# A per-head loop with a block of turns at each tile's end becomes a pipeline of 24 turns a tile

**Trace summary.** The page is one execution under the profiler, slowest core; times in us unless marked ns, Lnnn a source line. Parts: engine busy times, 40 slices in busy tenths (PEclk is TensorE's granted clock), DMA queues, the critical chain, the costliest instruction groups (busy, mean ns, idle before and its releaser), DMA issues.

```text
span 14838.4 us, 105882 instructions
## 1 busy us (share of the span) xinstructions
PE 6656.0 (45%) x26176; PEld 5474.4 (37%) x26176; DVE 5409.1 (36%) x24009; ACT 3876.0 (26%) x13697; POOL 8070.6 (54%) x8208
## 2 busy tenths in 40 slices
PE   3444444444444444444444444444444444444444
PEld 2333333333333333333333333333333333333333
DVE  3333333433334333333333333333333333333333
ACT  2222222222222222222222222222222222222222
POOL 5555555555555555555555555555555555555554
PEclk6766667666676666776667766666666676777667
DMA  2222222222222222222222222222222222222222
GB/s 81 73 69 79 72 76 74 69 79 70 74 75 70 78 70 74 74 72 77 71 73 75 73 75 73 71 76 73 75 72 72 77 73 75 73 70 78 73 74 63
DMA packets 425671, 1091.55 MB, mean 74 GB/s; under 512 B 143104, under 2 KB 162688, under 8 KB 425216
## 3 DMA queue, kind: packets, MB, share of 16 engines
q0 software_dynamic: 393216, 1074.27, 25.0%
q1 hardware_dynamic: 32000, 13.45, 0.3%
HBM read 1082.99 MB, written 4.19 MB: 73 GB/s over the span
## 4 chain that ended last, share of the span: by engine, by line
another core or an unknown queue 50%; DVE 25%; PE 17%; issue 5%; ACT 3%; DVEq 0%; POOL 0%; ACTq 0%; POOLq 0%
PE ps_kv L812 9%; PE ps_sim L812 4%; DVE is_cand L491 2%; DVE is_cand L494 2%; DVE best_u L451 2%; DVE row_idx L498 2%; DVE hid_e L570 1%; DVE best_u L441 1%; DVE left L439 1%; PE ps_acc L812 1%; DVE best L448 1%; ACT diag L744 1%; DVE best L432 1%; PE ps_at L812 1%
## 5 line engine op out<-in xcount | busy, mean ns | idle before, releaser
L369 POOL DMA_INDIRECT rows<-in_table_dram,row_idx x8192 | 8066.7, 985 | 6706.2 <-PE ps_kv L812 4214.7
L812 PE MATMUL ps_kv<-rows,diag 128*128 128x256 f32 x16384 | 4651.6, 443 | 40.3 <-ACT diag L744 40.3
L812 PEld LDWEIGHTS ps_kv<-rows,diag 128*128 128x128 f32 x16384 | 3643.4, 231 | 665.6 <-ACT diag L744 41.0
L744 ACT ACTIVATE diag<-ident,row_w 128x128 f32<-128x128 f32 x8192 | 2550.1, 390 | 0.0
L510 DVE TENSOR_TENSOR at_sm<-ps_at,causal 128x128 f32<-128x128 f32 x512 | 149.2, 292 | 6318.4 <-remote 5269.0
L925 PE MATMUL ps_at<-ident,at_pn 128*128 128x128 f32 x512 | 179.7, 351 | 3822.9 <-DVE at_pn L517 3695.3
L925 PEld LDWEIGHTS ps_at<-ident,at_pn 128*128 128x128 f32 x512 | 80.4, 157 | 3920.9 <-DVE at_pn L517 3779.1
L759 ACT ACTIVATE at_p<-at_sm,at_negmax 128x128 f32<-128x128 f32 x512 | 205.5, 401 | 4566.0 <-DVE at_negmax L511 4307.5
L812 PE MATMUL ps_acc<-wo_sb,at_oT_sb 128*128 128x128 f32 x1024 | 325.7, 410 | 2294.2 <-issue 1660.8
L812 PEld LDWEIGHTS ps_acc<-wo_sb,at_oT_sb 128*128 128x128 f32 x1024 | 203.0, 248 | 2397.8 <-issue 1688.9
L768 ACT COPY at_oT_sb<-ps_at 128x128 f32<-128x128 f32 x512 | 136.2, 266 | 2469.8 <-remote 1535.0
(11 more groups left out here) (147 smaller groups left out, 8473.4 us busy)
## 6 DMA issues: line engine op xcount, KB each, us to landing
rows<-in_table_dram,row_idx POOLq DMA_INDIRECT x8192
x_in<-in_x_dram SPq DMA_DIRECT2D x64, 64.0 KB, 1.7
out_dram<-out_sb SPq DMA_DIRECT2D x64, 64.0 KB, 1.6
adj_in<-in_adj_dram SPq DMA_DIRECT2D x64, 32.0 KB, 1.8
wq_pk_sb<-in_wq_pk_dram SPq DMA_DIRECT2D x1, 512.0 KB, 4.4
keys_sb<-in_keysT_dram SPq DMA_DIRECT2D x2, 256.0 KB, 5.6
wq_sb<-in_wq_dram SPq DMA_DIRECT2D x1, 512.0 KB, 6.5
wo_sb<-in_wo_dram SPq DMA_DIRECT2D x1, 512.0 KB, 7.5
```

The lines of the kernel that those rows point to most:

```text
L369: pool.indirect_dma_start(out=rows[:, slot, j, :], out_offset=None, in_=table, in_offset=bass.IndirectOffsetOnAxis(ap=row_idx[:, t.p, h, j ...
L744: ins = A.activation(diag[:, b, j, :], ident[:, :], ACT.Copy, scale=row_w[:, t.p, h, j:j + 1])
L812: return T.matmul(out, lhsT, rhs, start=start, stop=stop)
```

**Timings so far.**

| what | value |
|---|---|
| time, median of 3 executions (10847.61 to 10853.98) | 10850.04 us |
| span of the profiled execution | 14838.4 us |
| POOL busy / share of the span | 8070.6 us / 54% |
| PE busy / DVE busy / ACT busy | 6656.0 / 5409.1 / 3876.0 us |
| chain that ended last: another core or an unknown queue / DVE / PE | 50% / 25% / 17% |
| software DMA queue, share of 16 engines | 25.0% |
| granted PE clock, mean | 0.693 |

**Task.**

```python
# x (128, 64, 128) f32, adj (128, 64, 64) int32; H = 8 heads, 128 x 128 product keys, top 16
x = x + graph_attention(layernorm(x), adj, W, a)
xn = layernorm(x)
q = (xn @ Wq).reshape(b, n, 8, 128) * 128 ** -0.5
s, i = top_k(einsum(xn @ Wq_pk, pk_keys), 16)            # for each of two sides and 8 heads
score = s[0][..., :, None] + s[1][..., None, :]          # 16 x 16 pairs
index = i[0][..., :, None] + 128 * i[1][..., None, :]
best, at = top_k(score, 16); ind = take(index, at) + head * 16384
k = sum(softmax(best) * keys_table[ind]); v = sum(softmax(best) * values_table[ind])
x = x + causal_attention(q, k, v) @ Wo
x = x + message_passing(layernorm(x), adj, W_msg, W_upd, bias)
x = x + routed_gelu_ffn(layernorm(x), wr, br, w1, b1, w2, b2)
```

**Patch.**

- Each tile is 24 turns, one per row group (5, 6 or 5 of a head's 16 rows). Behind the weighing of a group comes at most one hop of an attention for a pair of heads, one stage of the next tile's front and choice, and one of the last tile's tail. The block of turns is gone.
- Attention is done for two heads at a time: transposes, scores, softmax and products each cover both. `Wo` is applied in one accumulation of eight matmuls at turn 4 of the next tile.
- The choice is made for four heads at a time. The candidates are split into nine blocks so that the first 20 contain all that the first 8 places can be. Scores and indices of the pairs lie in PSUM (`ps_pair`); each index has 2^15 times its place added, and the index of a chosen place is the smallest absolute difference from 2^15 times that place: one subtraction and one reduction for each half of the places, over 20 candidates for the first half and 54 for the second.
- The gathers are the same in number, size and slots. GpSimd now waits for a choice once in four heads.
- Before the first gather the first four heads are chosen, where it was two. The load of the inputs of the tile after next waits for the front's last use of them.

```diff
-BLOCKS = ((0, 1, 16), (1, 1, 8), (2, 2, 5), (4, 4, 3), (8, 8, 1))
+BLOCKS = ((0, 1, 0, 8), (1, 1, 0, 4), (2, 2, 0, 2), (4, 4, 0, 1),
+          (0, 1, 8, 8), (1, 1, 4, 4), (2, 2, 2, 3), (4, 4, 1, 2), (8, 8, 0, 1))
+CAND = sum(ni * nj for _, ni, _, nj in BLOCKS)          # 54
+NEAR = sum(ni * nj for _, ni, _, nj in BLOCKS[:4])      # 20
...
+        T_NORM0, T_PROJECT, T_EDGES, T_SOFTMAX, T_MIX, T_NORM1, T_QUERIES = 1, 2, 3, 4, 5, 6, 7
+        T_WO, T_NORM2, T_MESSAGES, T_SUMS, T_NORM3, T_HIDDEN, T_OUT = 4, 9, 10, 11, 12, 13, 15
+        T_SIMS = (8, 9, 14, 15)
+        T_MORE_QUERIES = (12, 13)
+        T_KEYS = (8, 10, 16, 18)
+        T_PAIRS = (12, 20)
...
 # GpSimd, for head h of tile t
-                    pool.wait_ge(choice_ready, t.n * 4 + h // 2 + 1)
-                    pool.wait_ge(kv_done, heads_before(t) + h + 1)
+                    if h % QUAD == 0:
+                        pool.wait_ge(choice_ready, t.n * 2 + h // QUAD + 1)
+                    pool.wait_ge(kv_done, t.n * H + h + 1)
...
 # VectorE
-                then(V.tensor_copy(top_f[:, :], top_u[:, :, :].rearrange("p e k -> p (e k)")))
-                then(V.tensor_tensor(is_cand[:, :, :], cand_pos[:, :].unsqueeze(1).to_broadcast([P, 2 * TOPK, CAND]),
-                                     top_f[:, :].unsqueeze(2).to_broadcast([P, 2 * TOPK, CAND]), ALU.is_equal))
-                own_i = is_cand[:, :, :].rearrange("p (e k) c -> p e k c", e=2)
-                then(V.tensor_tensor(own_i, own_i, pair_i[:, :, :].unsqueeze(2).to_broadcast([P, 2, TOPK, CAND]),
-                                     ALU.mult))
-                    mark(V.tensor_reduce(row_idx[:, t.p, hs, :].rearrange("p e k -> p (e k)"), is_cand[:, :, :],
-                                         AX.X, ALU.add))
+            def pair_rows(t, d, half):
+                ks = slice(half * 8, half * 8 + 8)
+                n = (NEAR, CAND)[half]
+                settle()
+                then(V.tensor_tensor(
+                    apart[:, :, :, 0:n], ps_pair[:, QUAD:2 * QUAD, 0:n].unsqueeze(2).to_broadcast([P, QUAD, 8, n]),
+                    top_place[:, :, ks].unsqueeze(3).to_broadcast([P, QUAD, 8, n]), ALU.subtract))
+                mark(V.tensor_reduce(row_f[:, :, ks], apart[:, :, :, 0:n], AX.X, ALU.min, apply_absolute_value=True))
...
 # TensorE
-                for m in range(1, H + 1):
-                    now = head_at(t, nt, m)
-                    if m >= 2:
-                        project(t, m - 2)
-                    if nt and m % 2 == 1:
-                        similarities(nt, m // 2)
-                    turn_k(t, m - 1)
-                    if now:
-                        weigh_rows(*now, 0)
-                    scores(t, m - 1)
...
-                project(t, H - 1)
-                turns(t, nt.next() if start else None)
+            def step(prev, t, nxt):
+                for turn in range(TURNS):
+                    h, group = divmod(turn, NG)
+                    weigh(t, h, group)
+                    of, k, part = pair_at(prev, t, turn)
+                    if of:
+                        if part == 0: turn_k(of, k, first=prev is None and k == 0)
+                        if part == 1: scores(of, k)
+                        if part == 2: turn_p(of, k)
+                        if part == 3: attend(of, k)
+                    if nxt:
+                        if turn == T_NORM0: turn_xn(nxt, 0)
+                        if turn == T_PROJECT: f_project(nxt)
...
+                    if prev:
+                        if turn == T_WO: t_wo(prev)
+                        if turn == T_NORM2: turn_xn(prev, 2)
...
```

More of the change, by code:

```diff
@@ L210, in build @@
         y_sb = sb("y_sb", [P, D])
[L213 to L218, removed]
+        ps_kv = [bank(f"ps_kv{i}") for i in range(2)]
+        ps_sim = [bank(f"ps_sim{i}") for i in range(2)]
+        ps_at = bank("ps_at")
+        ps_c = bank("ps_c")
+        ps_hid = bank("ps_hid")
+        ps_pair = ctx.enter_context(nc.psum_tensor("ps_pair", [P, 2 * QUAD, G], F32))
         gat_consts_loaded = sem("gat_consts_loaded")
@@ L248, in build @@
         choice_ready = sem("choice_ready")
-        rows_landed = [sems(f"rows_landed{h}_", len(ROW_GROUPS)) for h in range(H)]
+        rows_landed = [sems(f"rows_landed{h}_", NG) for h in range(H)]
         pool_go = sem("pool_go")
-        vec_go = sem("vec_go")
         diag_ready = sem("diag_ready")
@@ L331, in _ @@
             load(Tile(0, 1))
[L332 to L336, removed]
+            load_after(Tile(0, 0))
+            load_after(Tile(0, 1))
+            with sp.Fori(0, TILES // 2 - 2) as i:
+                load_after(Tile(i + 1, 0))
+                store(Tile(i, 0))
+                load_after(Tile(i + 1, 1))
+                store(Tile(i, 1))
+            for i in range(TILES // 2 - 2, TILES // 2):
+                store(Tile(i, 0))
+                store(Tile(i, 1))
             for p in range(2):
@@ L455, in pair_scores @@
+                    mark(V.max_index(best_u[:, e, side, 8:16], best[:, e, side, 8:16], left[:, c, :]))
+            def pair_scores(t, d):
                 settle()
[L456 to L469, removed]
@@ L471, in pairs_best @@
-            def pairs_best(t, q):
-                settle()
-                for e in range(2):
-                    mark(V.max(top_s[:, e, 0:8], pair_s[:, e, :]))
+                dve.wait_ge(sim_used, t.n * 4 + 2 * d + 2)
+                mark(V.tensor_copy(best[:, QUAD:2 * QUAD, 0, :], best_u[:, :, 0, :]))
+                then(V.tensor_scalar(best[:, QUAD:2 * QUAD, 1, :], best_u[:, :, 1, :], float(NKEY), None, ALU.mult))
+                at = 0
+                for i0, ni, j0, nj in BLOCKS:
+                    a = best[:, :, 0, i0:i0 + ni].unsqueeze(3).to_broadcast([P, 2 * QUAD, ni, nj])
+                    b = best[:, :, 1, j0:j0 + nj].unsqueeze(2).to_broadcast([P, 2 * QUAD, ni, nj])
+                    o = ps_pair[:, :, at:at + ni * nj].rearrange("p e (i j) -> p e i j", i=ni)
+                    mark(V.tensor_tensor(o, a, b, ALU.add))
+                    at += ni * nj
@@ L598, in step @@
-            def step(t, choose, start):
-                nt = t.next() if choose else None
-                for m in range(1, H + 1):
-                    scores_max(t, m - 1)
-                    if nt and m % 2 == 1:
-                        keys_first(nt, m // 2)
-                    scores_norm(t, m - 1)
-                    if nt and m % 2 == 1:
-                        keys_rest(nt, m // 2)
-                        pair_scores(nt, m // 2)
-                    elif nt:
-                        pairs_best(nt, m // 2 - 1)
-                turns(t, nt.next() if start else None)
+            def step(prev, t, nxt):
+                for turn in range(TURNS):
+                    of, k, part = pair_at(prev, t, turn)
+                    if of and part == 1:
+                        scores_max(of, k)
+                        scores_norm(of, k)
+                    if nxt:
+                        if turn == T_NORM0 - 1: f_norm0(nxt)
+                        if turn == T_EDGES: f_edges(nxt)
+                        if turn == T_SOFTMAX: f_sum(nxt)
+                        if turn == T_MIX: f_residual(nxt)
+                    if prev:
+                        if turn == T_WO: t_residual(prev)
+                        if turn == T_SUMS: t_sums(prev)
+                        if turn == T_HIDDEN: t_hidden(prev)
+                        if turn == T_HIDDEN + 1:
+                            t_gelu_arg(prev)
+                            t_gelu(prev)
+                        if turn == T_OUT: t_out(prev)
+                    if nxt:
+                        if turn == T_SUMS: f_adjacency(nxt)
+                        for q in range(4):
+                            if turn == T_KEYS[q]: keys_first(nxt, q)
+                            if turn == T_KEYS[q] + 1: keys_rest(nxt, q)
+                        for d in range(2):
+                            if turn == T_PAIRS[d]: pair_scores(nxt, d)
+                            if turn == T_PAIRS[d] + 1: pairs_first(nxt, d)
+                            if turn == T_PAIRS[d] + 2:
+                                pairs_rest(nxt, d)
+                                pair_rows(nxt, d, 0)
+                            if turn == T_PAIRS[d] + 3:
+                                pair_rows(nxt, d, 1)
+                                pair_weights(nxt, d)
+                own.restart()
@@ new lines, in begin @@
+            def begin(t):
+                f_norm0(t)
+                f_edges(t)
+                f_sum(t)
+                f_residual(t)
+                f_adjacency(t)
+                dve.wait_ge(consts_loaded, 16 * len(CONSTS))
+                V.tensor_copy(wr_sb[:, :], wr_col[:, 0:1].to_broadcast([P, P])).then_inc(consts_spread, 1)
+                dve.wait_ge(consts_spread, SPREAD)
+                for d in range(2):
+                    for q in (2 * d, 2 * d + 1):
+                        keys_first(t, q)
```

(265 more changed lines are left out.)

474 lines of the change are left out of this document (205 added, 269 removed).

**Estimate beforehand.** GpSimd's issue of 8192 gathers was taken as the bound: 10240 us of issue plus start and end made 10344, plus 15 made 10359; some loss left for smaller operations gave 10410 us, range 10340 to 10600.

**Effect.** Faster: a run takes 4.5% less time than it did.

The kernel after takes 10359.81 us (median of 4, 10359.2 to 10360.35) against 10852.01 us for the kernel before beside it (10847.61 to 10856.92): a ratio of 0.955, 95% interval 0.9538 to 0.9561, or 492 us less.

What follows compares the result with a forecast made beforehand.

Steps and rivals of the forecast that it cites:

- The pipeline: Removing the block of turns and pairing attention: claimed off the path, since four slots hold 80 us of issue.
- the 4215 us that GpSimd waits for freed slots: GpSimd's idle time ended by a freed slot in the profile: claimed nearly gone without the profiler.
- The loss of 506 us: Measured 10850 us over 10344; gathers beside DVE's wide operation pairs lose 2.16 us a pair, 256 pairs, at most 553 us.
- PSUM or not: Subtractions with indices from PSUM: loss about zero if they do not hold GpSimd up, else 190 us stays.
- The sum: Issue, start and end of the gathers, 10344 us, plus 15 us: 10359 us, up to 10550 us.
- 15 added: Choosing four heads before the first gather adds about 10 us, paired attention about 5 us at the end.
- The likeliest time: 10410 us for the kernel after, with some of the loss left for smaller operations.
- The range: 10340 to 10600 us for the kernel after.
- The strongest case against: In-order turns each wait for another engine's hop: 7.2 us instead of 6.67 gives 11060 us; chance of slower 0.04.

Runs made afterwards that it cites:

- the four variants: Kernel before: wide operations' one source in PSUM 10341.67 us, first doubled 11002.67, each cut in four 10586.68; kernel after: pair scores and indices in SBUF 10574.84.

**Why the prediction was right.**

**The main cause.** The kernel is bound by GpSimd issuing 8192 gathers, and in the kernel before VectorE's wide `tensor_tensor` operations (1728 elements in each partition, 1.96 us) with both sources in SBUF held some of them up. The change halves the number of such operations and reads the candidates' indices from PSUM, and the holding stops: gathers are busy 7771.2 us instead of 8270.0 in a second profile of the kernel before, 498.8 us less for a gain of 492. The old loop with nothing changed but one source of each wide operation in PSUM took 10341.67 us. With the pair scores and indices put back in SBUF alone, the new kernel took 10574.84 us: that is 276 us less than before with half as many wide operations, and PSUM brings the other 215.

**The pipeline was off the path, as forecast.** The forecast took the 4215 us that GpSimd waits for freed slots in the one profile at hand, whose span was 14838 us, to be nearly gone from the timed executions. A second profile of the same kernel, with a span of 10843.6 us, had 7.0 us of them, and the kernel after 8.5, both in waits no longer than the usual gap. The reason given, that the long span waits for rows to land, was wrong. In the packets of the long profile a gather's last one ends 1.46 us (median) behind the gather, as in the second profile; but TensorE weighs a row 69 us (median) after it has landed, against 6 us there. Rows lay ready and the compute engines were late. Nothing was there for 24 turns, paired attention or the spread tail to win; against the old loop with its wide operations freed, the new order is 18 us slower than the old one, by a later first gather (8.3 us), a longer end (4.9 us) and 3.1 us between in the spans.

**The loss of 506 us was read rightly from one pair, with luck.** The forecast took 2.16 us from a single pair of wide operations, times 256. The second profile gives 2.01 us over all 256 pairs, 515 us. The profile that it was read from gives only 1.16 us a pair over all, and its gathers exceed 0.946 us by 317 us in total (mean 985 ns), since GpSimd often stood idle for a slot when the operations ran. The single pair lay in a stretch without such waits; the total of its own page did not fill the gap.

**PSUM or not was left open, with 0 or 190 us.** It was zero: gathers beside a 1.96 us subtraction from PSUM take 0.95 us. With the pair scores and indices back in SBUF the new kernel took 215 us more. The 190 had scaled the loss by elements (4736 of 13824); what counts is how many separate instructions meet a gather and how long each lasts beyond the gather's start.

**The sum came out near the time partly by luck.** It was 10240 us of issue, 42.6 before, 61.7 behind, and 15 added, 10359 us. The issue was 10265 us from first to last start (1.2532 us a gather, not 1.25). The end had been read from the long profile, and was 37.0 us in the second one; 42.1 after. Two errors of 25 and 25 us cancelled. The later first gather (7.2 us against 10) and the longer end (5.1 against 5) were sized well; that paired attention is what makes the end longer no run shows.

**The likeliest time was 50 us too high**, because it kept some loss for smaller operations. All that gathers take beyond 0.946 us is now 7771.2 - 8192 x 0.946 = 22 us. The range held.

**The strongest case against**, turns of 7.2 us coupling the engines, did not come: a turn takes 10265 / 1536 = 6.68 us, what its gathers take.

**What to carry to other kernels.**

Where GpSimd issues the DMAs that bound a kernel, read the gaps and the longest issues, not its busy share: 75% busy was fully bound here. Then look at which VectorE instructions lie beside the long issues. Moving one source of them to PSUM, at equal work, was worth 4.7%, as much as the whole rewrite (4.5%), and cutting them in four half of it; reordering the engines' programs around them was worth nothing. Before a large rewrite for waits seen in one profile, compare its span with the unprofiled time, and take a second profile if they differ.

**What the runs showed of the hardware.**

A gather that starts under a VectorE operation with two SBUF sources ends 0.81 to 0.83 us after the operation does; alone it takes 0.95 us. It waits for the end of the instruction and not of the series: between two operations 0.03 us apart one gather gets through. The Trainium skill, SBUF — State Buffer, section "Who interferes with whom", says that a DVE instruction with two SBUF inputs contends with a GpSimd instruction that reads SBUF, and that one with at most one does not outside the 2-port modes. The gather takes its row indices from SBUF, and the runs agree: 1.55 to 2.65 us beside the wide operations of the kernel before, with two sources in SBUF, 0.95 with one in PSUM, 0.95 beside the one-source reduction.

The hold is mutual and goes by who starts first, but the gather's is short. Of the 512 wide operations in the second profile of the kernel before, 499 take 1.957 to 1.962 us; the other 13, up to 2.00 us, all start from 0.01 us before to 0.02 us after a gather's recorded start, and those gathers take their usual 0.95 us. An operation that starts 0.05 us or more after a gather neither waits nor holds it: the one at 5000.74 starts in the middle of a gather (5000.30 to 5001.25) and takes 1.96 us. So what the two share the gather needs for about 0.04 us at its start. That a held gather then needs only 0.82 us after the operation, 0.12 less than a whole one, suggests that the operation lets go about 0.1 us before its recorded end; that is an estimate, and 0.83 us subtractions on two SBUF sources bear it out, since gathers that start 0.13 us before the end of one take 0.95 us. The Trainium skill, SBUF — State Buffer, section "Summary: rules for kernel authors", has the second of the two to issue fully blocked until the first finishes. With the operation as first the runs agree, but for the last 0.1 us of it; with the gather as first they do not: it keeps the operation out for 0.04 us and not for its 0.95.

What stays open is the first profile of the kernel before: a span of 14838 us, 74 GB/s and thousands of microseconds of waits, where its second profile had 10843.6 us and 101 GB/s. Rows landed as soon behind their gathers in both. But the attention's masking on VectorE, which waits for TensorE's scores, began over 21 us after the end of the scores in a quarter of its 512 runs in the first, and never over 1.2 us after it in the second. What held the engines in between no run shows; the profiles of the kernel after and of the four variants have nothing like it.
